# Gate products, gate functions, squares and a beta copy moved within the first loop of a three-part kernel

## The edit

The gate products and functions move from steps 7 to 10 and bank 5 to steps 11 to 13 and bank 2. On TensorE the product of block 0 stands at the head of step 11 and waits for `bkT` of block 2; the product of block 1 stands ahead of the turning of the normalised rows of block 0 and waits for the gate function of block 0; those of blocks 2 and 3 end step 12. On ScalarE `put_beta` stands at the head of its step, ahead of the roots, and `square` comes one step later, in that of `project_q`. New waits keep bank 2 in order.

```diff
@@ ScalarE, put_beta
+                if c == 2:
+                    act.wait_ge(wT_ready, 4)
+                if c == 3:
+                    act.wait_ge(gate_ready, NB)
                 copy(ps[:, 2, :], beta[:, block_of(c)]).then_inc(beta_put, 1)
@@ ScalarE, loop over n
+                if n == 13:
+                    open_gate(3, 2)
                 if n + 2 < NSTEP:
                     one_minus(n + 2)
+                b = due(n, -6, 2)
+                if b is not None:
+                    put_beta(b)
+                if n == 11:
+                    open_gate(0, 2)
...
-                if 7 <= n < 7 + NB:
-                    open_gate(n - 7, 5)
...
-                b = due(n, -6, 2)
-                if b is not None:
-                    put_beta(b)
...
                 if b is not None:
                     affine_nT(b)
+                if n == 12:
+                    open_gate(1, 2)
+                    open_gate(2, 2)
...
-                b = due(n, -11, 2)
+                b = due(n, -10, 2)
                 if b is not None:
                     square(b)
@@ VectorE, open_gates
                 dve.wait_ge(nT_ready, c + 1)
+                dve.wait_ge(gate_ready, c + 1)
@@ TensorE, loop over n
                 if b is not None:
                     sum_squares(b)
+                if n == 11:
+                    pe.wait_ge(w_in, 16 * 6)
+                    pe.wait_ge(bk_ready, 3)
+                    project_gate(0, 2)
...
                     if b == 0:
-                        pe.wait_ge(gate_ready, NB)
+                        pe.wait_ge(gate_ready, 1)
+                        project_gate(1, 2)
+                        pe.wait_ge(beta_ready, NB)
                     turn_n(b)
...
-                if 7 <= n < 7 + NB:
-                    if n == 7:
-                        pe.wait_ge(w_in, 16 * 6)
-                        pe.wait_ge(beta_ready, NB)
-                    else:
-                        pe.wait_ge(gate_ready, n - 7)
-                    project_gate(n - 7, 5)
+                if n == 12:
+                    for c in (2, 3):
+                        pe.wait_ge(gate_ready, c)
+                        project_gate(c, 2)
```

## What the kernel has to compute

```python
q = _l2norm((x @ Wq).reshape(b, s, nh, d))
k = _l2norm((x @ Wk).reshape(b, s, nh, d))
v = (x @ Wv).reshape(b, s, nh, d)
beta = jax.nn.sigmoid(x @ Wbeta)
def step(state, inp):
    qt, kt, vt, bt = inp
    kk = kt[..., :, None] * kt[..., None, :]
    bb = bt[..., None, None]
    state = state * (1.0 - bb * kk) + bb * (vt[..., :, None] * kt[..., None, :])
    out_t = jnp.einsum('bhij,bhj->bhi', state, qt)
    return (state, out_t)
...
out = (out - mu) / jnp.sqrt(var + LN_EPS) * ln_g + ln_b
out = out * jax.nn.silu(x @ Wg)
return out @ Wout
```

## Where the time went without the edit

| | |
|---|---|
| median of 3 runs | 523.16 us (521.35 to 526.6) |
| profiled execution | 522.61 us, span 520.8 us |
| TensorE busy | 449.1 us (86%) |
| VectorE busy | 291.9 us (56%) |
| ScalarE busy | 232.0 us (45%) |
| GpSimd busy | 259.6 us (50%) |
| the 32 scans, L956 | first starts at 18.5 us, last at 123.3 us, 1.28 us each |
| gate functions, L633 | four of 0.60 us, from 45.7 to 53.4 us |

### One profiled run, no edit

The page is one execution under the profiler, slowest core; times in us unless marked ns, Lnnn a source line. Parts: engine busy times, 40 slices in busy tenths (PEclk is TensorE's granted clock), DMA queues, the critical chain, the costliest instruction groups (busy, mean ns, idle before and its releaser), DMA issues.

```text
span 520.8 us, 7941 instructions
## 1 busy us (share of the span) xinstructions
PE 449.1 (86%) x2774; PEld 311.9 (60%) x2774; DVE 291.9 (56%) x702; ACT 232.0 (45%) x359; POOL 259.6 (50%) x323
## 2 busy tenths in 40 slices
PE   7889797968678899999999999889777799999980
PEld 6444343424668788887976333335356797887860
DVE  5879778997221021424586999899774202221254
ACT  4768554433230242323048998876662112323220
POOL 5989665898544955455432000021625532545460
PEclk9989777877779999999999999999987799999995
DMA  5465752990179222124423443340101121121277
GB/s 132 142 200 187 231 156 78 328 281 26 43 252 295 82 63 66 56 75 170 135 89 97 102 102 93 91 157 1 42 14 39 42 82 36 55 82 52 62 236 202
DMA packets 50327, 60.87 MB, mean 117 GB/s; under 512 B 7152, under 2 KB 29296, under 8 KB 50288
## 3 DMA queue, kind: packets, MB, share of 16 engines
q1 hardware_dynamic: 42672, 47.50, 31.2%
q0 software_dynamic: 4608, 8.47, 5.0%
q10 hardware_dynamic: 3008, 4.40, 2.5%
HBM read 29.78 MB, written 25.31 MB: 106 GB/s over the span
## 4 chain that ended last, share of the span: by engine, by line
PE 48%; DVE 9%; issue 8%; ACT 5%; POOL 4%; another core or an unknown queue 3%; DMA 3%; ACTq 1%; POOLq 0%; DVEq 0%
PE ps L1305 40%; PE ps L1309 5%; DVE feat L1230 4%; PE ps L1451 2%; DMA last_got<-chosen_y 1%; POOL slots_x L485 1%; POOL read L476 1%; ACT rows_x L681 1%; ACTq L726 1%; ACT xnT L580 1%; ACT expo L839 1%; DMA chosen_y<-ye,y_to 1%; DMA slots_x<-rows_x,put_at 1%; DVE stats L987 1%
## 5 line engine op out<-in xcount | busy, mean ns | idle before, releaser
L537 POOL DMA_INDIRECT chosen_y<-ye,y_to x80 | 78.8, 985 | 79.2 <-DVE ye L1176 58.2
L485 POOL DMA_INDIRECT slots_x<-rows_x,put_at x64 | 62.8, 981 | 47.7 <-DVE put_at L1042 30.4
L1309 PE MATMUL ps<-ident 128*128 128x128 f32 x584 | 79.2, 298 | 8.3 <-issue 4.1
L711 ACT ACTIVATE hT<-ps 128x640 f32<-128x640 f32 x64 | 45.1, 704 | 87.6 <-issue 58.5
L1309 PEld LDWEIGHTS ps<-ident 128*128 128x128 f32 x584 | 74.8, 156 | 11.0 <-issue 6.3
L1230 DVE SCALAR_TENSOR_TENSOR feat<-expo,ps 128x1024 f32<-128x1024 f32 x64 | 76.4, 1216 | 2.4 <-ACT expo L839 2.0
L839 ACT ACTIVATE expo<-ps,minus_one 128x1024 f32<-128x1024 f32 x64 | 70.4, 1116 | 12.1 <-PE ps L1305 8.2
L1305 PE MATMUL ps<-cproj_sb,hT 128*128 128x128 f32 x640 | 74.6, 275 | 0.3
L1305 PEld LDWEIGHTS ps<-cproj_sb,hT 128*128 128x128 f32 x640 | 73.0, 192 | 0.9 <-issue 0.6
L1305 PE MATMUL ps<-xeT,cfc_sb 128*128 128x320 f32 x256 | 71.7, 433 | 2.1 <-DVE xeT L1141 2.1
L1141 DVE COPY xeT<-ps 128x640 f32<-128x640 f32 x16 | 13.2, 825 | 95.8 <-PE ps L1451 57.1
(11 more groups left out here) (226 smaller groups left out, 610.2 us busy)
## 6 DMA issues: line engine op xcount, KB each, us to landing
chosen_y<-empty_rows SPq DMA_DIRECT2D x32, 256.0 KB
decay<-k_rows SPq DMA_DIRECT2D x30, 256.0 KB, 4.9
stk<-part SPq DMA_DIRECT2D x96, 64.0 KB, 2.0
slots_x<-empty_rows SPq DMA_DIRECT2D x16, 325.0 KB, 6.1
xe<-slots_x SPq DMA_DIRECT2D x16, 325.0 KB
cfc_sb<-in_L_ffn_c_fc SPq DMA_DIRECT2D x2, 2048.0 KB, 9.3
got<-chosen_y SPq DMA_DIRECT2D x8, 256.0 KB
got<-chosen_y ACTq DMA_DIRECT2D x8, 256.0 KB
```

What stands on the lines that cost most here:

```text
L485: pool.indirect_dma_start(out=slots_x[k], out_offset=bass.IndirectOffsetOnAxis(ap=put_at[:, c, kk, t:t + 1], axis=0), in_=rows_x[:, kk * N ...
L537: pool.indirect_dma_start(out=chosen_y[k], out_offset=bass.IndirectOffsetOnAxis(ap=y_to[:, b, i:i + 1], axis=0), in_=ye[:, b, i * D:(i + 1 ...
L711: act.activation(hT[:, b, f, :].rearrange("p (a n) -> p a n", a=2), ps[:, 2 + 2 * (f % 2):4 + 2 * (f % 2), 0:HALF], ACT.Gelu).then_inc(h_r ...
L1309: pe.transpose(ps[:, bank, 0:P], ident[:], ident[:])
```

## Expected

VectorE was taken to set the pace: about 3.3 us gained, all lost by the gate multiplication, 2 to 3 us lost at the residual sum, about 1 us returned; +1 to +2 on 523.16 us, forecast 524.2, range 520.8 to 527.2.

## Measured

The edit hardly moved the run time (+0.5%).

The changed kernel took 524.3 us (median of 42 runs, 518.8 to 528.69); the kernel before, run beside it, took 521.19 us (42 runs, 517.55 to 526.6). The ratio is 1.005, with a 95% interval of 1.0032 to 1.0068: 0.5% of 521.19 us, or 2.6 us slower. The ratio counts fast runs alone; the two medians by themselves are 3.1 us apart. The profiled execution of the changed kernel took 526.45 us, its span is 524.7 us.

The account below looks back on a forecast made before the run.

Parts of the forecast that it names:

- +1 to +2 us: Whole kernel: the predicted sum of gains and losses, on top of 523.16 us, giving 524.2 us.
- nearly always busy from 34 to 75 us: Around the change: VectorE sets the pace, and what it waits for there moves all later steps.
- Two waits of VectorE in step 10 go: Step 10: waits of 2.15 us (beta copy) and 0.89 us (root) vanish; step 11 about 3 us earlier, some 0.3 more.
- All of this comes back at the gate multiplication: Steps 11 to 13: gate multiplication near 60.5 to 61.2 us against 60.42, so the 3.3 us are gone.
- The residual sum waits until about 66 us: Gate products of blocks 2 and 3 precede the output product; residual sum about 66 us instead of 63.55, losing 2 to 3.
- TensorE stands still as before and falls to half its clock after that: Before block 1's gate product: TensorE idles as before (3.11 us), then runs at 0.50 clock, a product taking 1.9 us.
- With the full clock products take 0.9 us: Other case, steps 11 to 13: full TensorE clock, residual sum at 63.8 us, later steps gain about 2 us, time 521 us.
- The clock and the later squares give about 1 us back: Faster clock after 65 us and later squares no longer holding up a decay (about 0.7 us) return 1 us or so.

## Looking back

### Why the prediction was right, and where it was not

The prediction was a little slower than before, +1 to +2 us and 524.2 us; the measured ratio of 1.005 is +2.6 us. That the forecast of 524.2 us lies so near the measured 524.3 is luck: it was counted from 523.16 us, and the kernel before measured 521.19 over more runs. The prediction also took VectorE to be nearly always busy from 34 to 75 us; it was busy for 32.42 of these 41 us, TensorE for 36.39. That VectorE's waits there move the later steps held all the same. **The main cause is that the gate products and functions were moved from steps 7 to 10 to steps 11 to 13, where the turned rows and the output product stand behind them, so that VectorE waits 3.85 us before the gate multiplication and 1.43 us before the residual sum. With the gates put back in steps 7 to 10 and the rest of the change kept, the kernel took 519.7 us, a ratio of 0.9973 (0.9944 to 1.0002) instead of 1.005: the move costs 0.77%, or 4.0 us.** The rest of the change, the early beta copy and the later squares, is by the same run worth a gain of 0.27%, which its interval does not set apart from none.

- *Two waits of VectorE in step 10 go, worth 3 us, and 0.3 us more for a product that no longer stands behind a gate product.* Held. The waits of 2.15 us for the beta copy and 0.89 us for the root of the layernorm are gone, and from the scan of step 10 to that of step 11 it is 5.06 us instead of 7.78, 2.7 us less. The small difference is a `shift` that took 0.48 us instead of 0.16, because it now comes while GpSimd is at work. The scan of step 10 also follows that of step 9 after 1.96 us instead of 2.36. The removal of the root's wait needs the gates gone: with the gates back, it was 1.14 us.
- *All of this comes back at the gate multiplication.* Held, and undersized. It was forecast for 60.5 to 61.2 us and came at 61.30, after a wait of 3.85 us; behind the scan of step 10 that is 12.15 us instead of 10.94. From the scan of step 11 to that of step 13 it took 8.81 us instead of 4.52, so this stretch alone took 4.3 us for the 2.7 gained. With the rows of block 0 turned ahead of the gate product of block 1, the wait was 1.25 us.
- *The residual sum waits until about 66 us.* Held: it came at 66.31 us, 17.16 us after the scan of step 10 instead of 14.07. In the kernel with the rows turned first the gate products of blocks 2 and 3 also came behind the output product; there its wait was gone and the distance 14.50 us, and it took 520.36 us, a ratio of 1.0013.
- *TensorE stands still as before and falls to half its clock after that.* The level was right, the place was not. The granted clock was 0.71 in 52 to 54 us and 0.50, the 1.2 GHz level, from 54 to 62 us; in the kernel before it was 1.00 until 58 us. TensorE had been busy for 0.32 of 2 us in 44 to 46 us and 0.69 in 46 to 48, where the kernel before had 2.00 and 2.00. Most of this gap goes with the clamp of the norms in step 8, which took 4.08 us and held back VectorE and with it the next product: with the gates moved just as far and a clamp of 1.27 us, TensorE was busy for 1.69 and 1.92 us in these stretches and its clock fell only at about 56 us. The Trainium skill, page "TensorE: Matmul & The Clock Gate", section "What's actually happening", says that the array is throttled unless its activity lifts the gate; the trace agrees, with 0.50 behind the idle stretch and 1.00 from 64 us on.
- *With the full clock products take 0.9 us and the time would be 521 us, 2 us under the kernel before.* This step failed. With transposes around the gate product of block 0, which kept TensorE busy, the clock stayed at 1.00, the 2.4 GHz level, and products took 1.0 to 1.1 us; yet VectorE still waited 2.50 us before the gate multiplication and 1.15 us before the residual sum, 15.22 us behind the scan of step 10 against 14.07 before. From that scan to the one of step 16 it was 21.97 us, level with the 22.08 of the kernel before and not 2 us shorter, and the kernel took 521.9 us, a ratio of 1.0049 (1.0021 to 1.0077). ScalarE's chain of normalised rows, one decay, a table load of 1.28 us and a gate function is not shortened by a faster TensorE: the gate product of block 1 began at 58.17 us, when VectorE had been waiting since 58.06 us for the rows that come behind it.
- *The clock and the later squares give about 1 us back.* The sum held: from the scan of step 14 to that of step 16 it is 4.20 us instead of 5.46. The reason given for 0.7 us of it is not shown: the kernel before without its clamp, with the squares where they had been, also had 1.96 us between the scans of steps 15 and 16, and no wait for the decay. So the wait can go without the later squares. TensorE's granted clock was back at 0.95 in 58 to 60 us in that execution, where the kernel before had 0.60 in 64 to 66, which may be why; that is not shown.

The sum of these stretches is +1.8 us from step 10 to step 16, within the +1 to +2 forecast. What lies between it and the measured 2.6 us is not settled. In the profiled execution of the changed kernel 2.94 us more were lost behind step 16, where a `shift` of 128x4 numbers took 2.89 us instead of 0.16. The prediction had no such term; but in four other kernels with the moved gates the same `shift` took 0.16 us, so it need not be part of the median. Leaving out the clamp, which waits for GpSimd, gained 0.55% in the changed kernel and 0.2% in that of before, so a part may be there; but the intervals are as wide as the difference. That the clamp alone makes the loss is ruled out by the kernel with the gates put back: its clamp took 3.84 us and the execution only 519.2 us. Open remains how much of the longer way at the gates reaches the time. Without the clamp the two kernels were 0.15% apart, inside the noise, though the changed one still needed 3.4 us more from the scan of step 10 to the residual sum.

### What to carry to other kernels

Work taken from in front of one wait has to go somewhere: before moving it, list what stands behind it in each in-order engine at the new place, and follow the whole ring (function, product, function) and not only its first member. Here the same four small products left VectorE a wait of 1.14 us in their old place, once the beta copy was early, and waits of 3.85 and 1.43 us ahead of rows and sums that it was about to ask for. Where a matrix product depends on another engine's function, let the products that others wait for go first, and look for the next product that this pushes back.

### What the runs showed of the hardware

In two places of the changed kernel's trace a short VectorE operation ended only when GpSimd's products had ended. This is GpSimd's timeline of the changed kernel around the clamp that ran from 41.44 to 45.52 us:

```profile
40.50 1.26 POOL L476 TENSOR_TENSOR read<-state,qT 128x512 f32<-128x512 f32 x1
41.72 1.27 POOL L467 TENSOR_TENSOR decay<-decay,bkT 128x512 f32<-128x512 f32 x1
42.95 1.27 POOL L476 TENSOR_TENSOR read<-state,qT 128x512 f32<-128x512 f32 x1
44.18 1.26 POOL L467 TENSOR_TENSOR decay<-decay,bkT 128x512 f32<-128x512 f32 x1
48.55 1.27 POOL L476 TENSOR_TENSOR read<-state,qT 128x512 f32<-128x512 f32 x1 [3.11 <-DVE state L965]
```

The clamp ended 0.08 us after the last product of the queue (45.44 us). The `shift` of 128x4 numbers ran 2.89 us, to 115.23 us, where GpSimd's product ended at 115.19:

```profile
112.71 1.27 POOL L476 TENSOR_TENSOR read<-state,qT 128x512 f32<-128x512 f32 x1
113.93 1.26 POOL L467 TENSOR_TENSOR decay<-decay,bkT 128x512 f32<-128x512 f32 x1
115.36 1.01 POOL L485 DMA_INDIRECT slots_x<-rows_x,put_at  x1 [0.17 <-issue]
```

The Trainium skill, page "SBUF — State Buffer", section "Who interferes with whom", says that a VectorE operation in a two-port mode, or with two inputs in SBUF while GpSimd reads SBUF, shares a port pair with GpSimd and that the later one blocks until the first is done. The trace agrees for the clamp (one input, both ends in SBUF) and for `shift` (two inputs in SBUF), while the reciprocal of the same 128x128 numbers took 0.95 us every time. By that rule alone the clamp, which began at 41.44 us while a product ran, would have had its turn when that product ended, at about 41.76; the measurement decides, and it shows the clamp passed over at three borders between GpSimd's products, at 41.72, 42.95 and 44.18 us, and through only when the queue was empty. In other executions it got in at a border: 1.02 us in the kernel before, 1.27 us in two of the edited ones, whose instructions up to step 10 are those of the changed kernel. What decides between the two is not shown. Such a wait can swallow what was gained ahead of it: in two kernels the scan of step 8 began 22.7 us after that of step 0, their clamps took 4.08 and 3.84 us, and the scan of step 10 began at 31.6 and 31.4 us; where step 8 began at 24.5 us, with a clamp of 1.02 us, it was 31.0 us. With the rows turned first step 8 began at 23.6 us, the clamp took 1.27 us and the scan of step 10 began at 29.7 us.
